# Local attention: the output projection in two halves, with a value projection between them

**Profiler page.** One profiled execution on the slowest core, in us unless ns is written; L12 is line 12 of the kernel. 1 busy time (PEld: TensorE's weight loads), 2 busy tenths in 40 slices (PEclk: granted clock), 3 DMA queues, 4 the chain that ended last, 5 costly groups with the idle time before them and its releaser, 6 DMA issues. The chain is left out here.

```text
span 4588.7 us, 172736 instructions
## 1 busy us (share of the span) xinstructions
PE 4320.0 (94%) x68794; PEld 2568.1 (56%) x68794; DVE 3279.9 (71%) x5779; ACT 2763.2 (60%) x5481; POOL 2196.4 (48%) x1997
## 2 busy tenths in 40 slices
PE   7999999998699999999999999999999999999995
PEld 4555555455356555555556555565555655555553
DVE  4656666565478777877777777777787777777772
ACT  4544555455366666666666666666666666666663
POOL 0000000000367666666666766766666676676661
PEclk9999999999799999999999999999999999999997
DMA  1000000000121112211121112211122111221112
GB/s 39 8 6 8 8 4 8 6 8 3 35 58 48 49 50 62 53 49 49 47 68 49 49 46 61 57 49 50 45 60 59 49 49 43 68 53 47 48 45 65
DMA packets 145061, 189.72 MB, mean 41 GB/s; under 512 B 34151, under 2 KB 66298, under 8 KB 144250
## 3 DMA queue, kind: packets, MB, share of 16 engines
q1 hardware_dynamic: 144250, 178.39, 14.4%
HBM read 29.39 MB, written 4.19 MB: 7 GB/s over the span
## 5 line engine op out<-in xcount | busy, mean ns | idle before, releaser
L1355 POOL TENSOR_TENSOR cs<-cs 128x512 f32<-128x512 f32 x768 | 978.0, 1277 | 524.6 <-DVE cs L1678 520.6
L1479 PE MATMUL psum<-wqkv,xw 128*128 128x512 f32 x2304 | 1192.4, 609 | 34.8 <-DVE tiled L1619 26.3
L1678 DVE TENSOR_TENSOR cs<-psum,rots 128x1024 f32<-128x1024 f32 x768 | 934.0, 1221 | 226.8 <-PE psum L1479 214.7
L1364 POOL TENSOR_TENSOR qk<-cs,rn 128x512 f32<-128x512 f32 x768 | 777.4, 1044 | 328.4 <-ACT rn L1546 301.9
L1562 ACT ACTIVATE sq<-psum 128x512 f32<-128x512 f32 x768 | 459.1, 598 | 615.2 <-DVE cs L1678 571.1
L1390 POOL MEMSET qTl<- 128x2048 f32 x1 | 1.8, 1805 | 1197.5 <-POOLq L510 1197.5
L1632 DVE TENSOR_REDUCE ss<-sq 128x8 f32<-128x512 f32 x768 | 520.2, 677 | 7.0
L1426 PEld LDWEIGHTS psum<-pT,vw 64*64 64x64 f32 x18624 | 400.7, 135 | 186.0 <-issue 185.7
L1484 PEld LDWEIGHTS psum<-ident,qk 128*128 128x128 f32 x3088 | 356.3, 142 | 225.7 <-issue 164.3
L1479 PEld LDWEIGHTS psum<-wqkv,xw 128*128 128x128 f32 x2304 | 368.6, 190 | 199.8 <-issue 175.1
L1484 PE MATMUL psum<-ident,qk 128*128 128x128 f32 x3088 | 443.5, 278 | 21.2 <-POOL qk L1364 16.1
(11 more groups left out here) (207 smaller groups left out, 6762.1 us busy)
## 6 DMA issues: line engine op xcount, KB each, us to landing
vw<-vl SPq DMA_DIRECT2D x768, 128.0 KB, 2.4
vw<-vl SPq DMA_DIRECT2D x672, 64.0 KB, 2.0
wqkv<-in_wqkv SPq DMA_DIRECT2D x42, 256.0 KB, 4.0
wol<-in_wol SPq DMA_DIRECT2D x7, 512.0 KB, 4.1
w1l<-in_w1l SPq DMA_DIRECT2D x7, 341.0 KB
xin<-in_x SPq DMA_DIRECT2D x9, 256.0 KB, 2.8
xr<-in_x SPq DMA_DIRECT2D x8, 256.0 KB, 2.8
sums<-sumout SPq DMA_DIRECT2D x8, 256.0 KB, 2.3
```

Source lines behind the costliest of these rows:

```text
L1355: summed_rot.done(nc.gpsimd.tensor_tensor(own, own, halves(cs[:, t % 2, j, 1, :])[:, :, ::-1, :], ALU.add), at)
L1364: rotated.done(nc.gpsimd.tensor_tensor(qk[:, j, :].rearrange("p (h c) -> p h c", c=EL), cs[:, t % 2, j, 0, :].rearrange("p (h c) -> p h c" ...
L1479: last = nc.tensor.matmul(ps[:, :], xw[:, t * P:(t + 1) * P], wqkv[:, col:col + BANK], start=True, stop=True)
L1678: parts.done(V.tensor_tensor(cs[:, t % 2, j, :, :].rearrange("p i (h c) -> p i h c", c=EL), twice, by_head, ALU.mult), at)
```

**Starting point.**

- time, median of 3 runs: 4588.73 us (4584.69 to 4589.64)
- the profiled execution's own time: 4590.51 us
- its span in the profile: 4588.7 us
- PE busy (matmuls): 4320.0 us, 94%
- DVE busy: 3279.9 us, 71%
- ACT busy: 2763.2 us, 60%
- POOL busy: 2196.4 us, 48%
- granted TensorE clock, mean: 0.987 of full speed

**Computes.**

```python
q, k, v = split(shift_tokens(x) @ Wqkv, 3)
q, k = rotary(l2norm(q) * qs), rotary(l2norm(k) * ksc)
out = local_attention(q, k, v)              # (b, n, 1024)
x = out @ Wo + x                            # the output projection
xn = layernorm(shift_tokens(x)) * g + bln
a, gate = split(xn @ W1 + b1, 2)
x = a * gelu(gate) @ W2 + b2 + x
```

**Change tried.** In `BODY` the sequence `y v.2.1` becomes `yf v.2.1 y`. The new step `yf` takes the bank of `y` and multiplies the first four blocks into it; `y` multiplies the last four and signals that the bank is full. The projection of the second half of the third tile's values, `v.2.1`, stands between. In the list for the last sequence the two halves stand side by side. The other engines skip `yf`. In the ring `v.2.1` now comes ahead of `y`.

```diff
-    qk.2.3 v.2.0 sa.1 pt.0.1 qk.3.0 s.1.0 s.1.1 n.2 w.1 y v.2.1 t.2.0
+    qk.2.3 v.2.0 sa.1 pt.0.1 qk.3.0 s.1.0 s.1.1 n.2 w.1 yf v.2.1 y t.2.0
     t.2.1 xt oa.0 t.2.2 t.2.3 o.0.0 o.0.1 qk.3.1 pt.1.0 pt.1.1 xn qk.3.2
...
-           + [("y",), ("xt",), ("xn",)] + hidden_chunks() + [("y2",)])
+           + [("yf",), ("y",), ("xt",), ("xn",)] + hidden_chunks() + [("y2",)])
...
+            def project_out(ps, blocks):
+                for c in blocks:
+                    last = nc.tensor.matmul(ps[:, :], wol[:, c, :], oTl[:, c, :], start=(c == 0), stop=(c == PAIRSL - 1))
                 return last
...
+                if kind == "yf":
+                    pe.wait_ge(o_loaded, rest_loads(l, s) * 16)
+                    ocopied.wait(pe, it, (T - 1, 0))
+                    project_out(psum[ring.take(pe, it, ("y",))], range(PAIRSL // 2))
+                    return
+                if kind == "y":
+                    ocopied.wait(pe, it, (T - 1, 1))
+                    settle(pe, passed)
+                    ring.steps.done(project_out(psum[ring.bank(("y",))], range(PAIRSL // 2, PAIRSL)), key)
+                    return
...
-                elif kind == "y":
-                    pe.wait_ge(o_loaded, rest_loads(l, s) * 16)
-                    ocopied.wait(pe, it, (T - 1, 1))
-                    for c in range(PAIRSL):
-                        last = nc.tensor.matmul(ps[:, :], wol[:, c, :], oTl[:, c, :],
-                                                start=(c == 0), stop=(c == PAIRSL - 1))
```

More of the change, by code:

```diff
@@ L1246, in readers @@
         return [(left, "state")]
-    ring = Ring(sem("filledl"), [(key, readers(key)) for key in order if key[0] not in ("n", "w", "sa", "oa")])
+    ring = Ring(sem("filledl"), [(key, readers(key)) for key in order if key[0] not in ("n", "w", "sa", "oa", "yf")])
     def wait_made(steps, eng, it, key, before):
@@ L1430, in output_half @@
                 return last
+            def project_out(ps, blocks):
+                for c in blocks:
+                    last = nc.tensor.matmul(ps[:, :], wol[:, c, :], oTl[:, c, :], start=(c == 0), stop=(c == PAIRSL - 1))
+                return last
             def fill(it, l, s, key):
@@ L1539, in read @@
                 t = at[0] if at else 0
-                if kind in ("up", "y2", "y", "w", "sa", "oa"):
+                if kind in ("up", "y2", "y", "w", "sa", "oa", "yf"):
                     return
@@ L1665, in read @@
                     inverted.done(V.reciprocal(rs[:, t % 2, :, :], suml[:, t % 2, :, :]), t)
-                if kind in ("n", "w", "sa", "oa", "v", "t", "pt", "o", "xn", "gate"):
+                if kind in ("n", "w", "sa", "oa", "v", "t", "pt", "o", "xn", "gate", "yf"):
                     return
```

**Estimate beforehand.** The prediction took TensorE, in its fixed order, to bound the transformer: a standstill of about 0.8 us in each of 48 trips, 38 us, on 4588.7 us gives 4627 us, with a range of 4608 to 4637 us.

**After the run.** New time over old: 1.0103, so slower.

| | before | after |
|---|---|---|
| median | 4586.71 us (4 runs, 4584.56 to 4589.64) | 4636.12 us (4 runs, 4631.77 to 4636.35) |
| profiled execution, own time | 4590.51 us | 4636.35 us |
| span in the profile | 4588.7 us | 4634.5 us |
| DVE busy | 3279.9 us | 3280.0 us |
| ACT busy | 2763.2 us | 2767.8 us |

The ratio of the times is 1.0103, with an interval of 1.009 to 1.0115: the kernel became slower by 1.0%, 49 us by the medians. Executions of one kernel differ by some 5 us here, and the two profiled ones are 4636.35 - 4590.51 = 45.8 us apart. The busy times of VectorE and ScalarE are nearly the same; the work did not grow, it stands further apart.

What follows compares the result with a forecast made beforehand.

Steps and rivals of the forecast that it cites:

- TensorE bounds the transformer, and its order is what counts: Transformer: TensorE walks one fixed order and hardly waits; the change adds and removes no matmul.
- The earlier values bring nothing: ScalarE's value copy comes some 3.5 us earlier, but TensorE does not wait for it here; the gain is small.
- a lead of ScalarE: At the key copies: with more slack for xm, 25.5 us of waits go, time near 4565 us; faster 0.06.
- The output projection ends 0.86 us later and the turn of xm had no slack: Before the turn of xm: VectorE's sum ends near 3049.0, TensorE stands about 0.8 us a trip, 38 us over 48.
- Nothing gives it back: Behind the turn of xm: the layer norm and everything on VectorE shift by the same amount, about 0.8 us a trip.
- the total: Whole kernel: 4588.7 us plus 38 us over 48 trips gives 4627 us; the last sequence's short part is unchanged.
- The rivals: Output projection, from the experiments: interrupting the open sum, or issuing it in two steps, is what costs; no chance given.

**Why the prediction was right in its mechanism and short in its sum.**

The main cause of the 49 us: TensorE waits in each of the 48 trips for VectorE's sum of output projection and residual, xm. It needs xm for `xt`, the step that turns xm for the layer norm. The waits booked in the 48 trips came to 0.7 us before and 33.1 us after, and the distance between the steps around them grew by 39.2 us. With the turn of xm moved behind one more step of independent work, and the split order kept, the kernel took 4590.72 us, against 4592.94 us for the kernel before in the same timings, a ratio of 0.9996 (0.9986 to 1.0005). The same move in the kernel before gave a ratio of 1.0002 (0.9993 to 1.0012), so it gains nothing by itself.

**TensorE bounds the transformer, and its order is what counts.** This held. VectorE's busy time went from 3279.9 to 3280.0 us, and the loop's loss is distance between TensorE's matmuls.

**The earlier values bring nothing.** This held. ScalarE's copy of the values started 8.03 us behind the first block of the output projection before and 4.59 us behind it after, and its 3.73 us of idle time became 3.28 us before its next copy. The values are read for the weighted sum much later in the trip. TensorE's wait for the key copies, the only place where a lead of ScalarE could have been paid out, was 25.5 us before and 27.9 us after.

**The output projection ends 0.86 us later and the turn of xm had no slack.** This held. The forecast was a standstill of about 0.8 us a trip, 38 us in all. It took a wait of 1.6 us, once, for one of the trips; it is the last sequence's, where nothing stands between the output projection and the turn, so it says nothing of the slack in the trips. The distance from the turns of queries to the turn of xm grew from 43.7 to 82.9 us over the 48 trips, 39.2 us, or 0.82 us a trip: 0.78 us in four of a layer's eight trips and 0.86 us in the other four. The profile books only 33.1 us as a wait in these trips. Before the change the modelled end of the turns of queries, 3047.43 + 1.04 = 3048.47 us, lay 0.17 us behind the start of the turn of xm, 3048.30 us, and this overlap has to be used up before any idle time is booked. The Trainium skill ("Perfetto Trace Analysis", Tensor Engine Instruction (MATMUL, LD_WEIGHTS)) says that a matmul's end in the profile is an estimate from its size and not an observation. The trace agrees in that starts and booked idle time differ here: the starts stand 0.78 us further apart in a trip whose wait is booked at 0.61 us. Distances between starts are the safer reading.

**Nothing gives it back.** This held nearly. The rest of the trip became 5.6 us shorter over the loop, out of 2740 us, for a reason that no run shows. This offsets two costs that the forecast had left out: 4.5 us ahead of the output projection, where the new order puts one register operation of a bank wait in front of the first weight load, and 2.0 us behind the turn of xm. The loop as a whole grew by 40.9 us, where 38 us was forecast.

**The step that fell short is the total.** The forecast was 4588.7 + 38 = 4627 us and the time 4636.12 us, 9 us above it, near the upper end of the range. Of those, 3 us are the loop's 40.9 against 38, and 2 us are the base, as the profiled execution of before took 4590.51 us. A further 5.2 us lie in the first part of the program, which the change does not touch; with them the terms overshoot the 9 us by about 1 us. Some 4.4 of the 5.2 us fall on the two short stretches at 120 and 291 us in which the granted clock was at the lower level, and which the profile of before has not.

These stretches seem to go with the execution rather than with the change. The kernel with the value projection ahead of both halves has both in its profile. The old order with the projection in two steps, and the kernel before with only the turn of xm moved, have the one at 120 us and another near 1014 us. The split order with the turn moved has neither. Of the four executions of the changed kernel, three with a mean granted clock of 0.985 to 0.986 took 4635.93 to 4636.35 us, and one with 0.987 took 4631.77 us. So part of the distance from 4627 to 4636 us is chance, and that the time still fell into the range does not show that the forecast knew of it. In the timings made together, the value projection ahead of both halves cost 4634.07 - 4592.94 = 41 us by the medians and 39 us by the ratio of 1.0084, about what the loop grew by.

**The rivals.** With the value projection ahead of an uninterrupted output projection the kernel took 4634.07 us, a ratio of 1.0084, with the same 33.1 us of wait in the trips; so the interruption of the sum is not the cause. With both halves side by side ahead of the value projection it took 4594.32 us, a ratio of 1.0008 (0.9999 to 1.0018); so the issue in two steps is not either. The new order also hands the banks round differently; with the turn of xm moved this stayed as in the changed kernel, and the loss was gone, so that is not it either, save for the 4.5 us ahead of the output projection, which stayed. The stretch from the first block of the output projection to the turns of queries took 7.83 us before and 7.82 us after in the trips shown.

That TensorE cannot help itself is seen in the order of its trace: during the wait the independent matmuls of the weighted values stand right behind the turn of xm, ready, and do not pass it. The Trainium skill ("TensorE: Matmul & The Clock Gate", Part 2, Step-by-step: what each phase is for) says that only weight loads may be pulled ahead and matmuls stay in program order. The trace agrees that no later matmul went ahead; written one place earlier by hand, the same matmuls filled the time and the 33.1 us of wait in the 48 trips went to nothing.

**What to carry to other kernels.**

Ahead of moving a step on the bounding engine, measure the distance from every producer that it delays to that engine's own next need of the result, with the other engine's work between. Here VectorE's sum took 1.39 us. Before, the value projection and two turns of queries covered it with 3048.30 - 3046.57 = 1.73 us, just enough; with the value projection gone from there, 0.87 us were left, and the 0.86 us taken were paid almost in full, 48 times. With the first half of the weighted values put in between, 2.03 us covered it, and no wait was left. Independent work belongs between the producer and its consumer, and not ahead of the producer; a result that comes earlier is worth something only where somebody waits for it.

**What the runs showed of the hardware.**

An accumulation of eight float32 blocks in one PSUM bank was left open here while another matmul with other weights filled another bank, at hardly any cost: 7.82 against 7.83 us for the nine float32 matmuls (eight blocks and the value projection) in the trips shown, and 375.56 against 374.75 us over 48 trips. Idle stretches of 0.6 to 1.0 us once a trip left the granted clock of the 48 trips at 1.00. And where a register operation of 0.03 us stood between the last semaphore instruction and the first weight load, TensorE's first matmul came 0.09 us later in each trip: the 48 stretches ahead of it came to 13.0 and 13.1 us in the two traces with the operation there, and to 8.5, 8.6 and 8.7 us in the three without.
